# Four instruction streams reordered around VectorE's two-SBUF-operand work in a four-layer residual kernel

### What does this kernel compute?

```python
x = x + L0(x)   # zX*lap_x + zY*lap_y + zR*x*(1-x), lap with reflected edges
x = x + L1(x)   # scores = tanh(x@W1 + b1)@v; masked softmax rows (prefix, postfix or cloze)
                # p@x / count of the unmasked
x = x + L2(x)   # x @ weight[subject].T + bias[subject]
x = x + L3(x)   # y = x + relu(x@Wd + bd)@Wu + bu, layer norm of y, * g + b
```

### What does the change do?

Nothing that is computed changes; instructions move within their engine's stream, and one wait is added.

- POOL: the neighbour sum of chunk 1 waits until `add_around` of chunk 0 is done; `rest_up` and `bias_rest` leave the place between `rest_x2` 1 and 2 and stand at the end of the call before, for batch m.
- PE: `score_hidden(0)` goes ahead of the transposes of chunk 2, and `adapter_up(1)` ahead of `score_hidden(1)`.
- ACT: `centre(0)` goes ahead of `keep_x3(4)`; `scale_rows(2)` ahead of `centre(1)`; `centre(3)` ahead of two scales and two tiles of x3; `hidden(0)` ahead of `keep_x1t(2)`.
- VectorE: `times_x(0)` goes up to stand behind x2's part 0; the moments of tile 5 go ahead of `diffuse(0)`; `rest_w(0)` and `rest_w(1)` stand around `add_around(1)`; `rest_w(2)` ahead of `add_around(2)`; `add_around(3)` ahead of `times_x(2)`; `rest_z(1)` to the end.

```diff
--- before.py
+++ after.py
@@ -540,6 +540,11 @@
                 pool.dma_start(out[bass.ds(b, 1), blk(t), :].rearrange("b p d -> p (b d)"),
                                o_sb[:, t % OB, :], accum_op=ALU.add).then_inc(stored[t % OB], 16)
 
+            def left_and_right_behind(m, c):
+
+                pool.wait_ge(around, NC * (m - 1) + c)
+                left_and_right(m, c)
+
             def rest_up(n, q):
                 pool.wait_ge(wuh_ready, n + 1)
                 pool.tensor_tensor(wul[:, q, :], wu[:, :], wuh[:, q, :].bitcast(F32),
@@ -566,6 +571,8 @@
                     constants()
                     pool.wait_ge(rows_summed, NJ)
                     open_slots()
+                    rest_up(m, 1 - q)
+                    bias_rest(m, 1 - q)
                     return
                 if b is not None:
                     root(b, 1)
@@ -583,15 +590,13 @@
                     finish(b, 1)
                     root(b, 3)
                 if m is not None:
-                    left_and_right(m, 1)
+                    left_and_right_behind(m, 1)
                 if n is not None:
                     rest_x2(n, q, 0)
                 if b is not None:
                     root(b, 4)
                 if n is not None:
                     rest_x2(n, q, 1)
-                    rest_up(n, q)
-                    bias_rest(n, q)
                 if b is not None:
                     finish(b, 2)
                 if n is not None:
@@ -616,6 +621,9 @@
                     finish(b, 7)
                 if n is not None:
                     root(n, 0)
+                if m is not None:
+                    rest_up(m, 1 - q)
+                    bias_rest(m, 1 - q)
 
             def open_slots():
 
@@ -892,16 +900,14 @@
                 if n is not None:
                     linear(n, q, 1)
                 if m is not None:
+                    score_hidden(m, 1 - q, 0)
                     transpose_x1(m, 1 - q, 2)
-                    score_hidden(m, 1 - q, 0)
                     transpose_x1(m, 1 - q, 3)
                 if n is not None:
                     adapter_up(n, q, 0)
+                    adapter_up(n, q, 1)
                 if m is not None:
                     score_hidden(m, 1 - q, 1)
-                if n is not None:
-                    adapter_up(n, q, 1)
-                if m is not None:
                     spread_scores(m, 0)
                     spread_scores(m, 1)
                     scores_by_row(m)
@@ -1131,12 +1137,11 @@
                     keep_alpha(n)
                 if m is not None:
                     scale_rows(m, 0)
+                    centre(m, 0)
                 if b is not None:
                     keep_x3(b, 4)
                     store_base(b, 4)
                     seed(b, 5)
-                if m is not None:
-                    centre(m, 0)
                 if n is not None:
                     round_x2(n, q, 0)
                 if b is not None:
@@ -1165,8 +1170,8 @@
                     round_w(n, 0)
                     round_w(n, 1)
                 if m is not None:
+                    scale_rows(m, 2)
                     centre(m, 1)
-                    scale_rows(m, 2)
                 if n is not None:
                     adapter_relu(n, 0)
                     adapter_relu(n, 1)
@@ -1180,21 +1185,21 @@
                     scale_rows(m, 3)
                     centre(m, 2)
                     keep_x1t(m, 1 - q, 1)
+                    centre(m, 3)
                 if b is not None:
                     scale(b, 6)
-                    scale(b, 7)
                 if n is not None:
                     keep_bias(n)
                     keep_x3(n, 0)
                     store_base(n, 0)
-                if m is not None:
-                    centre(m, 3)
+                if b is not None:
+                    scale(b, 7)
                 if n is not None:
                     keep_x3(n, 1)
                     store_base(n, 1)
                 if m is not None:
+                    hidden(m, 0)
                     keep_x1t(m, 1 - q, 2)
-                    hidden(m, 0)
                     keep_x1t(m, 1 - q, 3)
                     round_up(m, 1 - q)
                     hidden(m, 1)
@@ -1545,6 +1550,9 @@
                     add_carry(n, 0, 2)
                     add_carry(n, 0, 0)
                     add_carry(n, 0, 1)
+                if m is not None:
+                    times_x(m, 0)
+                if n is not None:
                     carry_products(n, 1)
                     carry_sums(n, 1)
                     add_carry(n, 1, 2)
@@ -1561,8 +1569,6 @@
                     add_carry(n, 2, 2)
                 if b is not None:
                     subtract_mean(b, 1 - q, 4)
-                if m is not None:
-                    times_x(m, 0)
                 if n is not None:
                     carry_products(n, 3)
                     add_carry(n, 2, 0)
@@ -1571,39 +1577,41 @@
                     add_carry(n, 3, 2)
                     add_carry(n, 3, 0)
                     add_carry(n, 3, 1)
-                if m is not None:
-                    diffuse(m, 1 - q, 0)
-                    add_around(m, 1)
                 if b is not None:
                     moments(b, 5)
                     subtract_mean(b, 1 - q, 5)
+                if m is not None:
+                    diffuse(m, 1 - q, 0)
                 if n is not None:
                     rest_w(n, 0)
+                if m is not None:
+                    add_around(m, 1)
+                if n is not None:
+                    rest_w(n, 1)
                 if b is not None:
                     moments(b, 6)
                     subtract_mean(b, 1 - q, 6)
                 if m is not None:
                     times_x(m, 1)
                     diffuse(m, 1 - q, 1)
-                    add_around(m, 2)
-                if n is not None:
-                    rest_w(n, 1)
-                    rest_w(n, 2)
                 if b is not None:
                     moments(b, 7)
                     subtract_mean(b, 1 - q, 7)
-                if m is not None:
+                if n is not None:
+                    rest_w(n, 2)
+                if m is not None:
+                    add_around(m, 2)
+                if n is not None:
+                    rest_z(n, 0)
+                if m is not None:
+                    add_around(m, 3)
                     times_x(m, 2)
                     diffuse(m, 1 - q, 2)
-                if n is not None:
-                    rest_z(n, 0)
-                if m is not None:
-                    add_around(m, 3)
-                if n is not None:
-                    rest_z(n, 1)
-                if m is not None:
                     times_x(m, 3)
                     diffuse(m, 1 - q, 3)
+                if n is not None:
+                    rest_z(n, 1)
+                if m is not None:
                     take_mask(m)
                 if n is not None:
                     moments(n, 0)

```

More of the change, by code:

```diff
@@ L1594, in program @@
                     subtract_mean(b, 1 - q, 7)
+                if n is not None:
+                    rest_w(n, 2)
                 if m is not None:
-                    times_x(m, 2)
-                    diffuse(m, 1 - q, 2)
+                    add_around(m, 2)
                 if n is not None:
@@ L1601, in program @@
                     add_around(m, 3)
+                    times_x(m, 2)
+                    diffuse(m, 1 - q, 2)
+                    times_x(m, 3)
+                    diffuse(m, 1 - q, 3)
                 if n is not None:
@@ L1604, in program @@
                 if m is not None:
-                    times_x(m, 3)
-                    diffuse(m, 1 - q, 3)
                     take_mask(m)
```

### What did one profiled run look like?

How to read it: one execution, slowest core, us unless ns; L and a number is a source line. 1 busy time by engine, 2 the same in 40 slices (tenths; PEclk the granted TensorE clock), 3 DMA queues, 4 the chain that set the end, 5 groups by cost and what they waited for, 6 DMA issues and landing times.

```text
span 618.9 us, 9325 instructions
## 1 busy us (share of the span) xinstructions
PE 574.5 (93%) x2934; PEld 441.4 (71%) x2934; DVE 478.4 (77%) x1168; ACT 335.5 (54%) x587; POOL 323.7 (52%) x279
## 2 busy tenths in 40 slices
PE   8995869999899998999899998999899998999996
PEld 2344756788659875788659885788658886688784
DVE  7536697679966998679956999679977899667456
ACT  4233457455746577465564657456664657445431
POOL 6543291368507673368516684187625684017421
PEclk8589879999999999999899999999999999999999
DMA  5576007693597457793596557892697656122362
GB/s 170 156 247 112 2 18 228 211 191 91 128 333 158 109 104 226 252 204 81 132 316 147 126 119 178 283 199 53 172 263 193 144 119 162 27 68 69 61 127 85
DMA packets 60000, 93.84 MB, mean 152 GB/s; under 512 B 10999, under 2 KB 15607, under 8 KB 59952
## 3 DMA queue, kind: packets, MB, share of 16 engines
q0 software_dynamic: 16544, 29.90, 29.6%
q1 hardware_dynamic: 34192, 46.58, 22.6%
q10 hardware_dynamic: 9216, 16.78, 7.4%
HBM read 61.26 MB, written 31.98 MB: 151 GB/s over the span
## 4 chain that ended last, share of the span: by engine, by line
PE 50%; DVE 37%; issue 7%; ACT 5%; POOL 1%; DMA 1%; SPq 0%; DVEq 0%; ACTq 0%; POOLq 0%
PE y L636 16%; DVE x2f L1451 9%; DVE xd L1316 6%; PE front_ps L672 6%; DVE xu L1284 6%; PE front_ps L695 5%; DVE x L1323 4%; DVE o_sb L1483 4%; PE front_ps L750 3%; PE front_ps L648 3%; DVE wtl L1418 2%; PE front_ps L680 2%; PE front_ps L686 2%; DVE stats L1467 2%; PE front_ps L636 2%
## 5 line engine op out<-in xcount | busy, mean ns | idle before, releaser
L533 POOL TENSOR_TENSOR norm<-norm 128x1 f32<-128x1 f32 x64 | 37.8, 591 | 187.2 <-DVE norm L1478 187.2
L636 PE MATMUL y<-wth,x2h 128*128 128x512 f32 x256 | 103.7, 405 | 10.6 <-DVE wtl L1418 10.6
L551 POOL TENSOR_TENSOR x2l<-x2f,x2h 128x1024 fp32r<-128x1024 f32 x32 | 81.9, 2561 | 45.6 <-ACT x2h L923 31.4
L636 PE MATMUL y<-wth,x2l 128*128 128x512 f32 x256 | 101.0, 395 | 0.0
L636 PE MATMUL y<-wtl,x2h 128*128 128x512 f32 x256 | 100.4, 392 | 0.0
L540 POOL DMA_DIRECT2D out<-o_sb x58 | 68.4, 1214 | 13.8 <-ACT o_sb L1054 10.5
L1467 DVE BATCH_NORM_STATS2 stats<-y 128x6 f32<-128x512 f32 x64 | 44.3, 692 | 39.3 <-PE y L636 39.3
L509 POOL TENSOR_TENSOR xd<-xn 128x1024 f32<-128x1024 f32 x28 | 61.7, 2206 | 24.7 <-DVE x L1323 16.6
L1451 DVE SCALAR_TENSOR_TENSOR x2f<-alb,small,front_ps 128x128 f32<-128x128 f32 x256 | 70.2, 337 | 2.2 <-POOL x2l L551 0.4
L750 PE MATMUL front_ps<-th_pt,x 128*128 128x129 f32 x512 | 68.2, 281 | 2.8 <-DVE x2f L1451 1.8
L750 PEld LDWEIGHTS front_ps<-th_pt,x 128*128 128x128 f32 x512 | 63.7, 191 | 9.3 <-DVE x2f L1451 6.2
(11 more groups left out here) (148 smaller groups left out, 1184.9 us busy)
## 6 DMA issues: line engine op xcount, KB each, us to landing
xn<-in_x SPq DMA_DIRECT2D x32, 512.0 KB, 11.3
out<-x ACTq DMA_DIRECT2D x58, 256.0 KB, 4.4
out<-o_sb POOLq DMA_DIRECT2D x58, 256.0 KB, 5.5
xu<-in_x SPq DMA_DIRECT2D x21, 512.0 KB, 11.0
xu<-in_x POOLq DMA_DIRECT2D x21, 512.0 KB, 7.6
wn<-in_L_cond_weight SPq DMA_DIRECT2D x8, 1024.0 KB, 5.4
wd<-in_L_cond_down_w SPq DMA_DIRECT2D x8, 256.0 KB, 5.3
wu<-in_L_cond_up_w SPq DMA_DIRECT2D x8, 256.0 KB, 4.1
```

The source lines that it names most:

```text
L551: pool.tensor_tensor(x2l[q][:, k, :], x2f[:, k % 2, :], x2h[q][:, k, :].bitcast(F32), ALU.subtract).then_inc(x2l_ready, 1)
L636: ins = mm(dst, lhs, rhs, start=first and q == 0, stop=last and q == len(parts) - 1, skip_group_check=True)
```

### How long did it take before?

| | before |
|---|---|
| median of 3 runs | 611.89 us (611.86 to 618.77) |
| profiled execution, its own time | 620.66 us |
| span of the profile | 618.9 us |
| PE busy | 574.5 us (93%) |
| DVE busy | 478.4 us (77%) |
| ACT busy | 335.5 us (54%) |
| POOL busy | 323.7 us (52%) |
| chain that ended last | PE 50%, DVE 37%, issue 7%, ACT 5% |

### What was predicted before the run?

The prediction took TensorE as the bound, with about 3.1 us of idle time a batch; 1.8 us plus about 0.6 us of waits, 2.4 us for each of 7 periods, made 17 us, giving 595 us, range 588 to 604 us.

### Did it help?

The kernel now needs 4.2% less time.

The kernel takes 589.94 us (median of 4 runs, 589.5 to 601.06). The kernel before took 611.89 us in the three runs of the table before, and 615.33 us with a fourth one (611.86 to 620.47). The ratio is 0.958 with a 95% interval of 0.947 to 0.969, which is against all four. Each time given in this document is the median of all runs of a kernel, but a ratio is one of means without the runs that a lower granted clock made over 1.5% slower than the fastest, so it can differ a little from the quotient of two medians. The profiled execution took 589.5 us, its span is 587.7 us.

The account below looks back on a forecast made before the run.

Parts of the forecast that it names:

- TensorE is the bound, and at most 3.1 us a batch can be won from its idle time: TensorE: busy 68.37 us of a 71.5 us period at full clock, so at most about 3.1 us idle per batch is winnable.
- the sum of 2.4 us: TensorE's waits: 1.8 us for the rest of the weights plus about 0.6 us of other waits, won in each period.
- The 1.8 us wait for the rest of the weights goes wholly: TensorE, first linear tile of a batch: VectorE reaches these rests 2 to 4 us sooner, so the 1.8 us wait vanishes.
- The other waits, 1.3 us, shrink by 0.6 us: TensorE's remaining small waits: of 1.3 us per batch, about 0.6 us goes.
- VectorE stands still for some 7 us a batch; the change takes three of four collisions away, and the one before the last probably stays: VectorE behind POOL: four stretched operations, some 7 us; first, second and most of last go, the addition before the last probably stays.
- most of VectorE's gain becomes slack: VectorE: whatever it gains beyond the shortened TensorE waits becomes slack and brings nothing.
- 7 periods: Whole kernel: the 2.4 us gain counted for each of 7 periods, 17 us in all.
- A new TensorE wait from the early centre factor and multiplication: Counter-case, TensorE's pooling: ScalarE and VectorE held back ahead of x2; a new 3 us wait per batch, ending about 616 us.
- A period of 71.5 us: Whole kernel before the change: one batch period taken as 71.5 us, with TensorE busy 68.37 us of it.

### Why was the prediction right, and where its sum was off?

The prediction gave 595 us with a range of 588 to 604, faster with a chance of 0.70. Measured were 589.94 us after 611.89 us, near the lower end of the range; the ratio is 0.958 (0.947 to 0.969).

The main cause is VectorE standing still behind POOL. A VectorE operation with two SBUF operands of 128x1024 that meets a POOL operation reading SBUF takes 2.5 to 3.4 us instead of 1.2 to 1.3 us. With POOL's rests filled with zeros, its neighbour sum cut to 64 columns and every instruction at its old place, the period of one batch fell from 70.1 to 66.9 us and the kernel to 586.4 us, where the kernel before took 609.2 us; the change as a whole brings the period to 67.3 us. Of the four such collisions in a period the two ahead of x2's last parts carry the gain. With the neighbour sum of chunk 1, the rest of the up weights and the bias rest moved alone, the period was 68.5 us; with the multiplication of chunk 0 and its centre factor moved up as well, and nothing else, it was 67.3 us, the gain of the whole change. The two do not simply add up: with POOL's old order put back in the changed kernel, the first of them was there again (2.52 us) and the period was 67.6 us, only 0.3 us longer.

Point by point:

- *TensorE is the bound, and at most 3.1 us a batch can be won from its idle time.* Its idle time in an undisturbed period was 3.18 us and became 1.07 us. The bound was too low as a bound on the gain, since another 0.71 us of busy time went as well: matmuls drawn out between waits that the list does not count. One run of 28 pooling matmuls took 4.07 us before and 3.29 us after, which fits VectorE freeing the PSUM banks sooner. This is the term that the sum of 2.4 us lacked. The sum gave 2.4 us of idle time, which was 2.1 us.
- *The 1.8 us wait for the rest of the weights goes wholly.* This step failed by a little: 0.4 us of it stays. Counted from bz, VectorE's addition of the adapter bias once a batch, it started the first of the three parts of these rests 5.0 us earlier (29.1 against 34.1 us) and the second 7.6 us earlier, but ended the third only 1.9 us earlier: the new order puts the moments of tile 7, a layer norm's row tile, ahead of it. With the old order behind x2, and only POOL's part and the early multiplication of the change, the third ended 3.0 us earlier and the wait was nil.
- *The other waits, 1.3 us, shrink by 0.6 us.* This held: the idle time other than that wait fell from 1.4 to 0.7 us. The waits ahead of TensorE's transposes went, and the one for the high part of the adapter's inner values (zh) grew from 0.4 to 0.6 us.
- *VectorE stands still for some 7 us a batch; the change takes three of four collisions away, and the one before the last probably stays.* Three went, but the two last changed roles: the one before the last went, and the last stayed stretched (2.70 us), as it now meets POOL's neighbour sum of chunk 2. VectorE's busy time fell by 4.3 us a period. That most of VectorE's gain becomes slack was right: the two collisions behind x2, with 3.6 us of standing still, were left in place in one run, and its period was still 67.3 us; with all four gone it was 66.9 us, so the two cost at most 0.4 us.
- *7 periods.* There are six full ones, and each gave 2.84 us, 17.0 us together, where the sum had 7 times 2.4. That the products agree is luck: the busy time that it left out made up for the seventh period, and for 0.3 us of idle time a period, that it counted too much. The end gave 0.4 us. The medians differ by 22 us; the rest is not put down to the change, as the opening moved between 47.2 and 62.1 us over the profiles with the granted clock, in the unchanged kernel alone between 48.9 and 62.1 us.
- *A new TensorE wait from the early centre factor and multiplication.* It did not come: TensorE's pooling matmuls show 0.1 us of wait in one period, before and after. With POOL's old order put back in the changed kernel there was a small one, 0.5 us for x2.
- *A period of 71.5 us.* It was read from windows of which one has a period at a lower clock in it, and the one that was counted holds 370 matmuls where a period has 364. An undisturbed period is 70.1 us. The sum did not hang on it.

The orders behind x2 on TensorE, VectorE and ScalarE, about half of the diff, were priced at nothing of their own, and that held for their sum: 67.27 us a period without them, 67.28 us with them. They are not neutral one by one. The changed kernel with TensorE's old order took 601.1 us, a period of 69.0 us. Of the 1.7 us, some 1.4 us are waits: for x1t, the transposed copy of x1, 0.9 us where the kernel without the three orders has 0.2 us, for zh 0.3 us and for the rest of the weights 0.4 us more. The wait for x1t fits ScalarE's new order, which does the tanh of the scores ahead of two copies of x1t; no run moved that tanh alone.

### What carries over to other kernels?

Look in the timeline for VectorE operations of one shape with two lengths, and ask which POOL operation ended where the longer one began to run; then price each collision by what stands behind it. Here the two ahead of work that frees PSUM banks, some 3 us of standing still, were worth 2.85 us a period together, and the two with slack behind them, 3.6 us, at most 0.4 us. Such prices do not add up: taking the first alone out was worth 1.6 us, and putting it back as the only one of its pair cost 0.3 us. Bound the gain by the idle time of the limiting engine plus what its own stretched runs hold, by comparing a run of equal instructions with its shortest occurrence. And measure a period between two occurrences of an instruction that comes once a batch, not by windows of equal width.

### What did the runs show of the hardware?

A POOL operation that only writes does not hold VectorE back. In the run with zeros in place of the rests, the multiplication of chunk 0 kept its length although POOL's fill of 1024 columns had begun 0.69 us earlier and ran 0.26 us into it:

```profile
193.14 1.22 DVE L1314 TENSOR_TENSOR xd<-xd,xn 128x1024 f32<-128x1024 f32 x1
```

```profile
192.45 0.95 POOL L550 MEMSET x2l<- 128x1024 f32 x1
```

The same page of the Trainium skill, in the same section, limits the conflict of a VectorE operation with two SBUF inputs to a GpSimd operation that reads SBUF; the two rows agree.

Nor does VectorE's operation on one SBUF and one PSUM operand wait: the 128-column steps that write x2 average 337 ns before and 341 ns after. In the kernel before, eight of them in a row take 2.15 us from 346.07 us, while POOL stands idle, and eleven take 2.91 us from 358.24 us, 1.3 us of which POOL spends on the rest of the bias: 0.27 and 0.26 us each.

A waiting VectorE operation got its turn between two POOL operations that follow on each other. In a second profile of the kernel before, VectorE's multiplication stands from 200.87 us, while POOL's rest of x2 runs to 202.58 us, and ends at 203.66 us; POOL's next operation, the rest of the up weights, took 2.27 us instead of the 1.37 us it takes at its new place:

```profile
200.87 2.79 DVE L1316 TENSOR_TENSOR xd<-xd,xn 128x1024 f32<-128x1024 f32 x1
...
200.20 2.38 POOL L551 TENSOR_TENSOR x2l<-x2f,x2h 128x1024 fp32r<-128x1024 f32 x1
202.54 2.27 POOL L545 TENSOR_TENSOR wul<-wu,wuh 128x512 fp32r<-128x512 f32 x1
```

The move of that rest also made a new collision, behind which there is slack: the four additions of the identity to the weights take 1.96 us where they took 0.89 us, and VectorE then still waits 1.67 us for TensorE's scores.
